# State additions first, the second norm on ScalarE, rows and block weights' addresses on VectorE

**Profiler page.** How to read it: one execution, slowest core, us unless ns; L and a number is a source line. 1 busy time by engine, 2 the same in 40 slices (tenths; PEclk the granted TensorE clock), 3 DMA queues, 4 the chain that set the end, 5 groups by cost and what they waited for, 6 DMA issues and landing times. The chain is left out here.

```text
span 337.3 us, 7899 instructions
## 1 busy us (share of the span) xinstructions
PE 266.4 (79%) x2912; PEld 225.7 (67%) x2912; DVE 205.9 (61%) x522; ACT 145.6 (43%) x272; POOL 204.7 (61%) x441
## 2 busy tenths in 40 slices
PE   2498998899699789969968996999918888777400
PEld 2387787787579677867957785887818776665300
DVE  6787493794479259558915954684825555566521
ACT  2368259245525714653471456254032554544100
POOL 6436685676678657667865766775781004755781
PEclk9999799999599979999997998999987999999955
DMA  7997014014004101400410200110034467799874
GB/s 260 315 345 239 3 65 126 0 64 127 0 3 148 43 0 59 132 3 0 145 47 8 103 17 2 63 64 2 3 96 124 125 187 238 239 305 325 267 249 155
DMA packets 33509, 39.61 MB, mean 117 GB/s; under 512 B 2480, under 2 KB 30656, under 8 KB 33472
## 3 DMA queue, kind: packets, MB, share of 16 engines
q1 hardware_dynamic: 30176, 30.69, 28.5%
q0 software_dynamic: 3072, 8.39, 7.8%
q10 hardware_dynamic: 224, 0.03, 0.1%
HBM read 20.23 MB, written 18.87 MB: 116 GB/s over the span
## 5 line engine op out<-in xcount | busy, mean ns | idle before, releaser
L1118 POOL DMA_INDIRECT x_in<-ys,rows x32 | 34.4, 1075 | 41.6 <-DMA ys<-y_blk 32.0
L578 ACT ACTIVATE e_neg<-ring,cols 128x512 f32<-128x512 f32 x32 | 22.0, 688 | 70.2 <-PE ring L243 69.3
L241 PE MATMUL ring<-xn_hi,w_hi 128*128 128x512 f32 x96 | 40.6, 423 | 1.5 <-DVE xn_lo L715 1.5
L730 DVE TENSOR_TENSOR energy<-ring,causal 128x512 f32<-128x512 f32 x64 | 39.4, 679 | 0.2 <-PE ring L298 0.2
L1107 POOL DMA_INDIRECT xs<-x_in,rows x32 | 32.1, 1005 | 11.7 <-issue 7.3
L243 PE MATMUL ring<-xn_hi,w_lo 128*128 128x512 f32 x96 | 39.1, 407 | 0.0
L242 PE MATMUL ring<-xn_lo,w_hi 128*128 128x512 f32 x96 | 39.1, 407 | 0.0
L363 PE MATMUL ring<-xT_blk,w_blk 128*128 128x128 f32 x156 | 25.4, 285 | 9.8 <-DVE w_blk L833 8.9
L363 PEld LDWEIGHTS ring<-xT_blk,w_blk 128*128 128x128 f32 x156 | 20.4, 191 | 14.3 <-ACT xT_blk L612 9.0
L754 DVE TENSOR_TENSOR g<-ring,uT 128x512 f32<-128x512 f32 x16 | 11.0, 686 | 25.0 <-ACT sq L595 23.6
L833 DVE COPY w_blk<-table 128x385 f32 x39 | 14.7, 377 | 15.8 <-issue 7.8
(11 more groups left out here) (155 smaller groups left out, 759.1 us busy)
## 6 DMA issues: line engine op xcount, KB each, us to landing
xs<-blank SPq DMA_DIRECT2D x4, 1280.0 KB, 10.8
x_blk<-xs SPq DMA_DIRECT2D x20, 256.0 KB, 4.0
ys<-y_blk SPq DMA_DIRECT2D x20, 256.0 KB, 2.7
x_in<-in_x SPq DMA_DIRECT2D x8, 512.0 KB, 4.0
o<-in_x SPq DMA_DIRECT2D x8, 512.0 KB, 4.9
out<-o SPq DMA_DIRECT2D x8, 512.0 KB, 4.2
energy<-in_w_in SPq DMA_DIRECT2D x4, 256.0 KB, 4.6
energy<-in_w SPq DMA_DIRECT2D x1, 512.0 KB, 6.7
```

The source lines that it names most:

```text
L241: pe.matmul(bk, w_h(k), x_h(k), start=(first and k == 0), stop=False, skip_group_check=skip)
L578: act.activation(e_neg[t][:, :], bk[:, :], ACT.Exp, bias=vecs[:, col:col + 1]).then_inc(s[f"{w}_exp"], 1)
L730: dve.tensor_tensor(energy[:, t, m, :].rearrange("p (c n) -> p c n", c=CH), bank(f"s{t}{m}", n)[:, :].rearrange("p (c x) -> p c x", c=CH), ...
L1118: pool.indirect_dma_start(out=x_in[n % 3][:, c, :], out_offset=None, in_=ys[0:blocks * P, :], in_offset=bass.IndirectOffsetOnAxis(ap=rows[ ...
```

**Starting point.**

| what | value |
|---|---|
| median of three runs | 339.02 us (337.09 to 339.25) |
| the profiled execution: its own time, and its span | 339.07 us, 337.3 us |
| busy in the span: PE, DVE, POOL, ACT | 266.4, 205.9, 204.7, 145.6 us |
| PE busy in 211 to 238 us, 238 to 254, 254 to 300 | 26.2, 8.7, 38.7 us |
| granted TensorE clock in the same three stretches | 0.98, 0.87, 0.97 of full speed |
| share of the chain that ended last: PE, POOL, DMA, issue, DVE, DVEq | 16, 7, 5, 4, 4, 2% |
| on that chain: x_blk loads, DVEq L832, w_blk L833, y_blk L841 | 4, 2, 1, 1% |
| `value_load` L832, `w_blk` copy L833, `y_blk` copy L841: how many | 39, 39, 39 |
| mean of one: `w_blk` copy, `y_blk` copy | 377, 420 ns |
| load of a pair of blocks (x_blk) from issue to landing, median | 4.0 us |

**Task.**

```python
xn = layernorm(x)
# attention branch: causal and linear, no softmax
q, k, v, u = xn@Wq.T+bq, xn@Wk.T+bk, xn@Wv.T+bv, xn@Wu.T+bu
u, v = silu(u), silu(v)
q, k, v = heads(q), heads(k), heads(v)       # 8 heads of 32
q, k = elu(q), elu(k)
out = (tril(q @ k.T)) @ v                    # n = 2048
out = scale * out / (rms(out) + 1e-8)
attn = (u * out) @ Wo.T + bo
# mixture of 8 experts, one chosen for each token
top1 = argmax(xn @ Wg.T)
xhat = layernorm(xn)
y = sum over e of (top1 == e) * (gelu((xhat*s_e + b_e) @ W1_e + b1_e) @ W2_e + b2_e)
return x + attn + y
```

**Change tried.** Six things change at once:

- TensorE issues the first pair of chunks' key-value products between the two transposes of the next norm, instead of behind both. VectorE does both state additions and the mean square ahead of `xnT_lo`, instead of around it.
- The second norm (`norm_twice`) of tiles 2 to 7 moves from GpSimd to the end of ScalarE's tick.
- The tokens' rows are worked out by VectorE in `find_rows`, in seven instructions, after `mask(i, 0)` of the next tick; GpSimd did it in ten, at the end of `book`. GpSimd's `book_next` and the next `book` wait for it.
- VectorE's `norm_stats` moves from before `mask(i, 1)` to after `gated(i, 0)`.
- In the last tick, the addition of the squares and `gated_lo` move from GpSimd to VectorE.
- `expert_of_blocks` runs twice: over six tiles in tick 5, over all eight in the last tick. The addresses of 24 blocks are read in ticks 5 and 6 (12 in each, between `choose_expert` and `gated(i, 1)`), those of 4 more in the last tick, and those of the last 11 one by one in the block loop.

```diff
+EARLY = CH * (TILES - 2)
...
                 if norm_next:
                     pe.wait_ge(s["logit"], 4 * n + 3)
                     transpose_xn(m, 0, bank("xnT0", i))
+                kv_pair(n, 0)
+                if norm_next:
                     pe.wait_ge(s["logit"], 4 * n + 4)
                     transpose_xn(m, 1, bank("xnT1", i))
-                kv_pair(n, 0)
...
+            def norm_twice(n):
+                act.wait_ge(s["shift"], n + 1)
+                act.wait_ge(s["norm"], n + 1)
+                for c in range(CH):
+                    last = act.activation(x_in[n % 3][:, c, :], x_in[n % 3][:, c, :], ACT.Identity,
+                                          bias=shift[:, 1, c:c + 1], scale=rstd[:, 1, c:c + 1])
+                last.then_inc(s["xh"], 1)
...
                     act.preload_act_table(ACT.Exp)
+                    norm_twice(m)
...
+            def find_rows(n):
+
+                wide = [P, CH, NE]
+                dve.wait_ge(s["booked"], booked(n, "first"))
+
+                dve.tensor_tensor(place[:, :, :], counts[:, 0:CH * NE].rearrange("p (c e) -> p c e", c=CH),
+                                  fill[:, :].unsqueeze(1).to_broadcast(wide), ALU.add).then_inc(s["place"], 1)
+                dve.wait_ge(s["place"], 3 * n + 1)
+                dve.wait_ge(s["booked"], booked(n, "jump"))
+                dve.scalar_tensor_tensor(near[:, :, :], place[:, :, :], float(P),
+                                         jump[:, :].unsqueeze(1).to_broadcast(wide), ALU.is_lt, ALU.mult
+                                         ).then_inc(s["near"], 1)
...
+                dve.tensor_copy(rows[:, n, :], row_f[:, :]).then_inc(s["rows"], 1)
...
+            def load_experts(j, k):
+                dve.wait_ge(s["expert"], 1 if k <= EARLY else 2)
+                for block_ in range(j, k):
+                    weights_at[block_] = dve.value_load(expert[block_:block_ + 1, 0:1], min_val=0,
+                                                        max_val=(NE - 1) * WROW)
 
             def weights_block(k):
...
-                at = dve.value_load(expert[k:k + 1, 0:1], min_val=0, max_val=(NE - 1) * WROW)
-                dve.tensor_copy(w_blk[k % 4][:, :], flat(table[:, :, :])[:, bass.ds(at, WROW)]
+                dve.tensor_copy(w_blk[k % 4][:, :], flat(table[:, :, :])[:, bass.ds(weights_at[k], WROW)]
                                 ).then_inc(s["weights"], 1)
+
+            def square_sum(n):
+
+                dve.wait_ge(s["sq"], 2 * (n + 1))
+                dve.tensor_tensor(sq[:, 0, :], sq[:, 0, :], sq[:, 1, :], ALU.add).then_inc(s["sq_sum"], 1)
+
+            def gated_lo(n, t):
+                dve.wait_ge(s["g_hi"], 2 * n + t + 1)
+                dve.tensor_tensor(g_lo[:, t, :], g[:, t, :], f32(g_hi[:, t, :]), ALU.subtract).then_inc(s["g_lo"], 1)
...
                 mask(i, 0)
+                if i:
+                    find_rows(i)
                 elu(n, "q", 0, bank("q0", i))
                 elu(n, "q", 1, bank("q1", i))
+                mask(i, 1)
+                gated(i, 0, bank("att0", i))
                 if norm_next:
                     norm_stats(m)
-                mask(i, 1)
-                gated(i, 0, bank("att0", i))
                 for c in range(CH):
                     logits_out(n, c, bank(f"v{c}", i))
                 choose_expert(n)
+                if i == TILES - 3:
+
+                    expert_of_blocks(TILES - 2)
+                if i >= TILES - 3:
+                    j = (i - (TILES - 3)) * EARLY // 2
+                    load_experts(j, j + EARLY // 2)
                 gated(i, 1, bank("att1", i))
+                add_states(n, 0)
+                counts_out(n, bank("count", i))
+                add_states(n, 1)
+                mean_square(i, bank("ssq", i))
                 if norm_next:
                     xnT_lo(m, 0, bank("xnT0", i))
                     xnT_lo(m, 1, bank("xnT1", i))
-                add_states(n, 0)
-                counts_out(n, bank("count", i))
-                mean_square(i, bank("ssq", i))
-                add_states(n, 1)
                 reciprocal(i)
...
             def last_tick(i):
                 mask(i, 0)
+                find_rows(i)
                 mask(i, 1)
                 gated(i, 0, bank("att0", i))
                 gated(i, 1, bank("att1", i))
+                square_sum(i)
+                for t in range(KT):
+                    gated_lo(i, t)
+                expert_of_blocks(TILES)
                 mean_square(i, bank("ssq", i))
+                load_experts(EARLY, EARLY + 4)
                 reciprocal(i)
-                expert_of_blocks()
...
                     product_block(k)
+                    if EARLY + 4 + k < BLOCKS:
+                        load_experts(EARLY + 4 + k, EARLY + 5 + k)
...
                 if n + 1 < TILES:
                     book_next(n)
-                if m < TILES:
-                    norm_twice(m)
-
-            def last_tick(i):
-                squares(i)
-                gated_lo(i, 0)
-                gated_lo(i, 1)
-                root(i)
 
             for i in range(TILES - 1):
                 tick(i)
-            last_tick(TILES - 1)
+            root(TILES - 1)
```

More of the change, by code:

```diff
@@ L46 @@
 LAST = "s00 s01 s02 s03 s10 s11 s12 s13 att0 att1 ssq wo01 wo23".split()
-BOOK = "fill over over2 opened sum1 sum2 sum3 end first base jump row near far row1 row2 row3 row4 row5 row6 spent begin full gap moved open".split()
+BOOK = "fill over over2 opened sum1 sum2 sum3 end first base jump spent begin full gap moved open".split()
 SIGNALS = (
@@ L64 @@
     "v_pe v logit "
-    "top hit ranked win onehot count_pe counted booked rows scattered_even scattered_odd "
+    "top hit ranked win onehot count_pe counted booked place near own row rows scattered_even scattered_odd "
     "s0_pe s1_pe s2_pe s3_pe masked att kv state "
@@ L161, in build @@
         near = sb("near", [P, CH, NE])
+        row_f = sb("row_f", [P, CH])
         rows = sb("rows", [P, TILES, CH], U32)
@@ L775, in choose_expert @@
                 dve.wait_ge(s["count_pe"], n)
-                dve.wait_ge(s["rows"], n)
                 last = dve.tensor_tensor(onehot[:, :, :], hit[:, :, :], win[:, :].unsqueeze(2).to_broadcast(wide),
@@ L805, in counts_out @@
                 dve.wait_ge(s["count_pe"], n + 1)
-                dve.wait_ge(s["booked"], booked(n - 1, "row") if n else 0)
                 dve.tensor_copy(counts[:, :], bk[:, 0:(CH + 1) * NE]).then_inc(s["counted"], 1)
-            def expert_of_blocks():
-                dve.wait_ge(s["booked"], booked(TILES - 1, "first"))
-                dve.wait_ge(s["row_const"], 1)
[L813 to L816, removed]
+            def find_rows(n):
[8 more added lines that the diff above has]
+                                         ).then_inc(s["near"], 1)
+                dve.tensor_tensor(place[:, :, :], place[:, :, :], base[:, :].unsqueeze(1).to_broadcast(wide), ALU.add
+                                  ).then_inc(s["place"], 1)
+                dve.wait_ge(s["near"], n + 1)
+                dve.wait_ge(s["place"], 3 * n + 2)
+                dve.tensor_tensor(place[:, :, :], place[:, :, :], near[:, :, :], ALU.add).then_inc(s["place"], 1)
+                dve.wait_ge(s["place"], 3 * n + 3)
+                dve.tensor_tensor(near[:, :, :], place[:, :, :], onehot[:, :, :], ALU.mult).then_inc(s["own"], 1)
+                dve.wait_ge(s["own"], n + 1)
+                dve.tensor_reduce(row_f[:, :], near[:, :, :], AX.X, ALU.add).then_inc(s["row"], 1)
+                dve.wait_ge(s["row"], n + 1)
+                dve.tensor_copy(rows[:, n, :], row_f[:, :]).then_inc(s["rows"], 1)
@@ new lines, in dve_program, with expert_of_blocks @@
+            weights_at = {}
+            def expert_of_blocks(tiles):
+                time = 1 if tiles < TILES else 2
+                dve.wait_ge(s["booked"], booked(tiles - 1, "first"))
+                dve.wait_ge(s["row_const"], 1)
+                begun = past[:, 0:tiles, :]
+                dve.tensor_scalar(begun, first_block[:, 0:tiles, :], block_col[:, :], None, ALU.is_le
+                                  ).then_inc(s["past"], 1)
+                dve.wait_ge(s["past"], time)
+                dve.scalar_tensor_tensor(begun, end_block[:, 1:tiles + 1, :], block_col[:, :], begun, ALU.is_gt, ALU.mult
@@ L817, in expert_of_blocks @@
                                          ).then_inc(s["expert0"], 1)
-                dve.wait_ge(s["expert0"], 1)
-                dve.tensor_tensor(begun, begun, which[:, :, :], ALU.mult).then_inc(s["expert1"], 1)
-                dve.wait_ge(s["expert1"], 1)
+                dve.wait_ge(s["expert0"], time)
+                dve.tensor_tensor(begun, begun, which[:, 0:tiles, :], ALU.mult).then_inc(s["expert1"], 1)
+                dve.wait_ge(s["expert1"], time)
                 dve.tensor_reduce(expert_f[:, :], flat(begun), AX.X, ALU.add).then_inc(s["expert2"], 1)
-                dve.wait_ge(s["expert2"], 1)
```

(8 more changed lines are left out.)

**Estimate beforehand.** TensorE, busy nine tenths of the ticks, waits at each tick's end for a GpSimd, ScalarE and VectorE chain. Terms 0, plus 10, minus 4 and minus 5 us sum to plus 1 us: 340 us, range 332 to 347.

**After the run.** Run time went up by 3.7%.

The kernel with the change takes 352.32 us, the median of ten runs (350.83 to 356.86); the kernel before takes 340.34 us over its ten runs. The ratio is 1.0368, with a 95% interval of 1.0320 to 1.0415: slower by 12.0 us.

A forecast was written before the change was run, and what follows sets the result against it.

The forecast's parts named there:

- The reads hold the gate of ticks 5 and 6: Twelve address reads a tick, 7.4 us, before VectorE's second gate: 4.5 us lost in tick 5, 5.5 us in tick 6.
- Ticks 0 to 5 come out even: Moved state additions save 1.3 us; later statistics start the norm's chain 2 us later: 0 us, within 0.5 us a tick.
- its worst case: Late gate drops TensorE's clock for Wo products of ticks 5 and 6, each read costs 0.8 us: 347 us; slower 0.32.
- The last tick, minus 4 us: At the end, the product with Wo starts near 249 us instead of 253.1, by the move to VectorE: minus 4 us.
- The blocks, minus 5 us: Reads leave the path of the weights' copies, but 11 remain and pair loads take part of the gain: minus 5 us.

**Why the prediction was right and wrong.**

The measured time, 352.3 us, lies above the forecast 340 us and above its range of 332 to 347. The forecast was a sum: nothing for ticks 0 to 5, plus 10 us for the reads in ticks 5 and 6, minus 4 us in the last tick, minus 5 us in the blocks. The main cause of the slowdown is the block of 24 address reads in ticks 5 and 6: with the reads alone put back into the block loop the kernel took 342.9 us instead of 352.3, and with nothing but the early reads added to the old kernel it took 350.7 us instead of 340.9. The forecast had that cost. It missed because the other parts, which were to pay for it, lost time in the early ticks and brought less at the end.

- **The reads hold the gate of ticks 5 and 6, plus 10 us: right.** The forecast had twelve reads at 7.4 us, standing before the second gate, with ScalarE's key tokens and TensorE's key-value products behind it. In the trace of after the gate waits 7.85 and 7.38 us on VectorE's sequencer, and the key-value products of tick 5 wait 7.29 us. Compared with the same kernel without early reads, the two ticks are longer by 5.5 and 5.1 us. That 7.4 us fitted so well is in part luck: the price of a read was the sum of two median durations of the old kernel, 0.43 and 0.19 us, and the same sum in the changed kernel, 0.50 us, would have given 6 us for twelve.
- **Ticks 0 to 5 come out even: wrong, and this is the step that failed.** The forecast set the saving of the state additions against statistics that come 2 us late, and booked zero. When VectorE copies the counts of tick 4, the kernel with the change is 8.4 us behind (186.8 us against 178.3), and 8.0 us with the reads put back; the traces overstate the difference of the medians by some 3 to 5 us. The step had the idle time but not what it does to TensorE's clock. With the statistics and the rows late, TensorE idles 1.09 and 2.36 us ahead of the key-value products, and these and the products with Wo behind them mostly run at half clock (1.2 GHz instead of 2.4): in four of the ticks 1 to 5 the granted clock is 0.88 or 0.89 over the whole tick and in one 0.95, where the old kernel had 0.94 or 0.95 in four and 1.00 in one. The old kernel idled 2.7 to 4.4 us a tick there, but in pieces further apart: in tick 4, 0.66 and 1.92 us ahead of the first key-value products and 1.82 us ahead of the second, with the clock at half only from the second on. The length of a gap alone does not decide it: with the reads put back, the tick with 0.95 had the same gaps, and the products behind them still took 0.46 us instead of 0.66. What does decide it is not shown. When 16 useless transposes a tick filled most of the gap, the clock stayed at 1.00, ticks 1 to 5 fell from 30.9 to 29.2 us, below the 29.7 of the old kernel, and the kernel took 333.9 instead of 342.9 us. With the clock held the even balance is nearly right: the one tick of the old kernel at 1.00 took 29.5 us. The forecast named a falling clock only as its worst case, and only for ticks 5 and 6. The Trainium skill, page "TensorE: Matmul & The Clock Gate", Part 1, says that activity is what releases the throttle; the run with the added transposes agrees.
- **GpSimd's part was left out of that step.** The forecast looked at the statistics alone and did not see that `find_rows` stands behind the first mask, so that GpSimd waits up to 5.9 us for the rows before it can scatter, book and come to the next norm. With reads and rows put back the kernel took 328.3 us, with reads and statistics 332.1 us, with all three 324.2 us, against 342.9 us with the reads put back alone. Late statistics cost 10.9 us beside late rows and 4.1 us without them. At a clock of 1.00 in both, a tick takes 29.2 us with late rows and statistics and 27.5 us without, so the lateness itself costs up to 1.7 us a tick beside the clock (the added transposes are part of the 29.2).
- **The last tick, minus 4 us: right in mechanism, given back in part.** The product with Wo starts 1.3 us after g_hi instead of 5.8, and without the early reads the stage is 3.5 us shorter (21.1 us against 24.5). In the whole change only 1.4 us are left, and putting the reads back brings 2.1 us. Of these, 0.9 us is the wait at the reciprocal, which four of the reads hold; where the rest comes from is not shown.
- **The blocks, minus 5 us: too large.** They take 57.0 us instead of 59.2, and 58.6 us with the reads put back, so taking the reads out of the weights' path brought 1.6 us; 3.6 us where the reads alone were moved. Why it was not more is open.

So there was a gain to be had: state additions first, second norm on ScalarE, and the last tick's additions on VectorE, without the other three moves, make 324.2 us, 15.8 us less than before. Which of those brings how much was not separated. The split between clock and lateness is from one kernel with added work; that filler shows what a held clock is worth there, not that nothing else in the tick moved.

**What to carry to other kernels.**

An address read into a register stopped VectorE's sequencer for 0.62 to 0.69 us here; moving a block of them into a tick pays only if the engine's idle time there covers the whole block, and if nothing that others wait for stands behind it in program order. A new gap on TensorE can cost twice, once as idle time and once as the half clock of the work behind it: here 3.45 us a tick came with a granted clock of 0.88 to 0.95, and 1.68 us with 1.00 in four ticks of five. Where two results reach the same consumer at nearly the same time, judge both moves together: undoing either may seem worth little by the wait lines, and both lie on the loop that sets the tick.

**What the runs showed of the hardware that was not expected.**

- Added work made a kernel faster: 16 more 128x128 transposes a tick in idle time of 3.45 us took 9.0 us off the whole, with the granted clock at 1.00 instead of 0.88 to 0.95.
- The busy time of the same 2912 matmuls is not a constant: 276.7 us with the change, 265.0 us with reads, statistics and rows put back, 266.4 us before.
- The median durations of a read's two sequencer instructions add up to 0.50 us, but twelve in a row take 7.38 us: a cost per read is taken from the gap that a run of them leaves, not from the rows of its instructions.
